# Attention scores of a graph layer: the maximum of two exponentials per source tile instead of one exponential of the maximum

### Which function is being tuned?

```python
h = x @ W
e_src = h @ a_src
e_dst = h @ a_dst
e = jax.nn.leaky_relu(e_src[src] + e_dst[dst], NEG_SLOPE)      # NEG_SLOPE = 0.2
m = jax.ops.segment_max(e, dst, num_segments=n_nodes)
w = jnp.exp(e - m[dst])
z = jax.ops.segment_sum(w, dst, num_segments=n_nodes)
alpha = w / z[dst]
out = jax.ops.segment_sum(h[src] * alpha[:, None], dst, num_segments=n_nodes)
```

### Which lines change?

Instead of the second branch (Identity with a bias) on ACT, add and maximum on DVE and one exponential on ACT, ACT now takes the exponentials of both branches, each with its bias, for every source tile, and DVE takes the maximum of two source tiles (500 columns) in one instruction. The exponential of the first branch goes straight into `e_buf`, that of the second into one of two buffers of two source tiles each. ACT may run two pairs of source tiles ahead of DVE; for the third it waits for the first maximum. It may also only start once `e_buf` has been read for the block before, which `att_ready` says. In layer 1, DVE now reaches the scores of block 0 at query tile 8, in place of 7, and ACT still at tile 7; in layer 2, ACT takes all of them between two copies of the mixer, where it took only the second branches there and the exponential after the second copy.

```diff
--- before.py
+++ after.py
@@ -788,7 +788,7 @@
 
         AT_R = AT_B + D
         row_s, row_1, row_2 = (cut(AT_R + N * n, N) for n in range(3))
-        e2_buf = [cut(AT_R + N * 3 + n * 2 * R, 2 * R) for n in range(4)]
+        e2_two = [cut(AT_R + N * 3 + n * 4 * R, 2, 2 * R) for n in range(2)]
         best = sb("best", [P, T])
         m_sum = sb("m_sum", [P, T])
         m_col = sb("m_col", [P, T])
@@ -817,11 +817,8 @@
                 self.rows_ld = sem(f"first_rows_loaded_l{l}")
                 self.more_ld = sem(f"other_rows_loaded_l{l}")
 
-                self.act_gate = sem(f"act_gate_l{l}")
-                self.dve_gate = sem(f"dve_gate_l{l}")
                 self.slope_ready = sem(f"slope_ready_l{l}")
                 self.score_ready = sem(f"score_ready_l{l}")
-                self.score_exp = sem(f"score_exp_l{l}")
                 self.att_ready = sem(f"att_ready_l{l}")
                 self.z_sum = sem(f"z_summed_l{l}")
                 self.z_mm = sem(f"z_in_psum_l{l}")
@@ -876,35 +873,25 @@
                 nc.vector.scalar_tensor_tensor(cc[:R, 1, :], self.ed[:R], NEG_SLOPE, m_col[:R], ALU.mult, ALU.subtract).then_inc(self.m_step, 1)
 
             def score_act(self, act, b):
-                self.slopes_act(act, b)
-                self.exp_act(act, b)
-
-            def slopes_act(self, act, b):
                 act.wait_ge(self.more_ld if b else self.rows_ld, 16)
-                for j in range(T):
-                    if j % 2 == 0:
-
-                        act.wait_ge(self.score_ready, b * T + (4 if j < 4 else j + 2))
-                        act.sem_inc(self.act_gate, 1)
-                    nc.scalar.activation(e2_buf[j % 4][:R], row_2[:R, b * 2 * R:(b + 1) * 2 * R], ACT.Identity,
-                                         bias=es02[:R, j:j + 1]).then_inc(self.slope_ready, 1)
-
-            def exp_act(self, act, b):
-                act.wait_ge(self.score_ready, b * T + (T + 4))
-                nc.scalar.activation(e_buf[:R], e_buf[:R], ACT.Exp).then_inc(self.score_exp, 1)
+                act.wait_ge(self.att_ready, b + 1)
+                cols = slice(b * 2 * R, (b + 1) * 2 * R)
+                for c in range(T // 2):
+                    if c >= 2 or b:
+                        act.wait_ge(self.score_ready, b * (T // 2) + c - 1)
+                    for j in (2 * c, 2 * c + 1):
+                        nc.scalar.activation(e_buf[:R, j, :], row_1[:R, cols], ACT.Exp, bias=self.es[:R, j:j + 1])
+                        last = nc.scalar.activation(e2_two[c % 2][:R, j % 2, :], row_2[:R, cols], ACT.Exp, bias=es02[:R, j:j + 1])
+                    last.then_inc(self.slope_ready, 1)
 
             def score_dve(self, dve, b):
-                dve.wait_ge(self.more_ld if b else self.rows_ld, 16)
-                dve.wait_ge(self.att_ready, b + 1)
-                for j in range(T):
-                    if j % 2 == 0:
-                        dve.wait_ge(self.slope_ready, b * T + (j + 2))
-                        dve.sem_inc(self.dve_gate, 1)
-                    nc.vector.scalar_tensor_tensor(e_buf[:R, j, :], row_1[:R, b * 2 * R:(b + 1) * 2 * R], self.es[:R, j:j + 1], e2_buf[j % 4][:R],
-                                                   ALU.add, ALU.max).then_inc(self.score_ready, 1)
+                for c in range(T // 2):
+                    dve.wait_ge(self.slope_ready, b * (T // 2) + c + 1)
+                    two = e_buf[:R, 2 * c:2 * c + 2, :]
+                    nc.vector.tensor_tensor(two, two, e2_two[c % 2][:R], ALU.max).then_inc(self.score_ready, 1)
 
             def att_dve(self, dve, b):
-                dve.wait_ge(self.score_exp, b + 1)
+                dve.wait_ge(self.score_ready, (b + 1) * (T // 2))
                 if b:
                     dve.wait_ge(self.y_mm, b * 3)
 
@@ -918,9 +905,11 @@
 
             def first_score_dve(self, dve):
 
-                dve.sem_inc(self.score_ready, 4)
+                self.score_dve(dve, 0)
+
+            def open_scores_dve(self, dve):
+
                 dve.sem_inc(self.att_ready, 1)
-                self.score_dve(dve, 0)
 
             def invert_dve(self, dve, b):
                 dve.wait_ge(self.z_mm, b + 1)
@@ -1483,9 +1472,8 @@
                 for t in (4, 5):
                     store_xa(t)
                 copy_mix_part(1)
-                g2.slopes_act(act, 0)
+                g2.score_act(act, 0)
                 copy_mix_part(2)
-                g2.exp_act(act, 0)
                 for t in range(6, T):
                     store_xa(t)
 
@@ -1631,6 +1619,8 @@
                         dve.wait_ge(g1.best_found, T)
                         g1.shift_dve(dve)
                     if t == SCORE_AT:
+                        g1.open_scores_dve(dve)
+                    if t == ATT_AT - 1:
                         g1.first_score_dve(dve)
                 norm_q(T - 1)
 
@@ -1806,6 +1796,7 @@
                 mix_low_left(0)
                 best_of(9)
                 g2.shift_dve(dve)
+                g2.open_scores_dve(dve)
                 mix_row_sums(1)
                 mix_low_right(0)
                 mix_last_row_sum(1)
```

### Where does the old version spend its time?

The page is one execution under the profiler, slowest core; times in us unless marked ns, Lnnn a source line. Parts: engine busy times, 40 slices in busy tenths (PEclk is TensorE's granted clock), DMA queues, the critical chain, the costliest instruction groups (busy, mean ns, idle before and its releaser), DMA issues.

```text
span 957.8 us, 11268 instructions
## 1 busy us (share of the span) xinstructions
PE 920.9 (96%) x4248; PEld 647.8 (68%) x4248; DVE 605.6 (63%) x1059; ACT 211.3 (22%) x357; POOL 69.3 (7%) x118
## 2 busy tenths in 40 slices
PE   7999999999899999999999989999999999999995
PEld 7565666666555677878778655587877878566663
DVE  2778865662688695655744478676888877662222
ACT  4110132222244323312221100320302111021120
POOL 1110000000000000000000010000000000323231
PEclk9999999999999999999999999999999999999999
DMA  9983400000410241000000194380220318924430
GB/s 292 354 263 99 1 2 1 1 1 2 167 58 33 87 132 50 32 32 3 34 0 34 54 348 187 131 297 19 79 98 1 98 39 326 355 83 131 118 131 31
DMA packets 42885, 100.60 MB, mean 105 GB/s; under 512 B 8004, under 2 KB 18745, under 8 KB 42576
## 3 DMA queue, kind: packets, MB, share of 16 engines
q1 hardware_dynamic: 31360, 63.25, 21.1%
q0 software_dynamic: 4688, 20.87, 6.4%
q10 hardware_dynamic: 6784, 15.75, 4.4%
HBM read 76.59 MB, written 30.15 MB: 111 GB/s over the span
## 4 chain that ended last, share of the span: by engine, by line
PE 62%; DVE 6%; DMA 2%; issue 2%; ACT 2%; SPq 0%; POOL 0%; DVEq 0%; ACTq 0%; POOLq 0%
PE ps L948 27%; PE ps L1010 12%; PE ps L144 6%; PE ps L2290 5%; PE ps L2268 5%; PE ps L966 3%; DMA mem<-mT_d 1%; PE ps L2252 1%; DMA x_d<-mem 1%; PE ps L2098 1%; PE ps L2177 1%; DVE mem L903 1%; DVE mem L865 1%; ACT mem L889 0%; DVE mem L1688 0%
## 5 line engine op out<-in xcount | busy, mean ns | idle before, releaser
L144 PE MATMUL ps<-mem 128*125 128x384 f32 (+1 forms) x816 | 277.6, 490 | 5.2 <-DVE mem L1698 2.7
L948 PE MATMUL ps<-mem 125*128 125x250 f32 x1200 | 256.6, 374 | 2.8 <-DVE mem L1733 1.9
L948 PEld LDWEIGHTS ps<-mem 125*128 125x128 f32 x1200 | 226.6, 189 | 30.6 <-DVE mem L1733 2.5
L144 PEld LDWEIGHTS ps<-mem 128*125 128x125 f32 x816 | 148.6, 188 | 103.9 <-issue 8.9
L1010 PE MATMUL ps<-mem 128*125 128x384 f32 x336 | 112.0, 488 | 0.1
L1010 PEld LDWEIGHTS ps<-mem 128*125 128x125 f32 x336 | 61.8, 187 | 44.0 <-issue 3.1
L889 ACT ACTIVATE mem<-mem,es 125x250 f32<-125x250 f32 x100 | 42.7, 492 | 146.7 <-DVE mem L903 63.7
L2290 PE MATMUL ps<-mem 128*128 x156 | 53.5, 493 | 1.7 <-DVE mem L1996 1.0
L2268 PE MATMUL ps<-mem 128*128 x156 | 52.4, 485 | 0.0
L456 DVE TENSOR_TENSOR mem<-mem 128x2560 f16<-128x2560 f16 (+1 forms) x50 | 50.9, 1078 | 0.0
L917 DVE TENSOR_REDUCE z_part<-mem 125x250 f32<-125x2500 f32 x10 | 45.8, 4578 | 6.4 <-DMA bg_row<-L_ffn_bg 6.3
(11 more groups left out here) (262 smaller groups left out, 948.9 us busy)
## 6 DMA issues: line engine op xcount, KB each, us to landing
mem<-L_ffn_W SPq DMA_DIRECT2D x8, 1152.0 KB, 11.8
mem<-L_gnn_W SPq DMA_DIRECT2D x3, 2304.0 KB, 21.6
x_d<-mem ACTq DMA_DIRECT2D x10, 384.0 KB, 2.3
xa_d<-mem ACTq DMA_DIRECT2D x10, 384.0 KB, 8.2
mem<-x_d POOLq DMA_DIRECT2D x5, 768.0 KB, 11.7
mem<-xa_d SPq DMA_DIRECT2D x10, 384.0 KB, 3.9
mT_d<-mem SPq DMA_DIRECT2D x10, 375.0 KB, 2.6
mem<-mT_d SPq DMA_DIRECT2D x10, 375.0 KB, 7.5
```

Source lines behind the costliest of these rows:

```text
L144: last = nc.tensor.matmul(ps[:R, bank + a, 0:HALF + a * more], lhs[:, k, :], w[:, k, a * HALF:(a + 1) * HALF + a * more], start=(k == 0), ...
L948: last = nc.tensor.matmul(ps[:, n, k % 2 * 2 * R:(k % 2 + 1) * 2 * R], x_all[:R, j, k * P:(k + 1) * P], att[:R, j, :], start=(j == 0), sto ...
```

### How fast was the old version?

| what | value |
| --- | --- |
| time, median of 3 (lowest to highest) | 961.55 us (959.42 to 962.0) |
| the profiled execution: its own time, its span | 959.5 us, 957.8 us |
| PE busy | 920.9 us, 96% of the span |
| DVE busy | 605.6 us, 63% |
| ACT busy | 211.3 us, 22% |
| second branch on ACT (L889), 250 columns | 100 instructions, 42.7 us |
| exponential on ACT (L894), 2500 columns | 10 instructions, 22.9 us |
| add and maximum on DVE (L903), 250 columns | 100 instructions, 41.7 us (20.8 and 20.9) |
| `att` on DVE (L911) | 10 instructions, 2.755 us each |
| `shift_q` on DVE (L1579, L1582, L1584), 768 columns | about 0.95 us each |
| PE from 388 to 545 us, and from 664 to 786 us | busy 157.0 of 157 us, and 121.98 of 122 us |
| PE from 320 to 344 us, and from 600 to 625 us | busy 22.15 of 24 us, and 22.42 of 25 us |
| granted TensorE clock | at least nine tenths of full speed in each of the 40 slices |

### Faster or slower?

Slower: a run takes 0.82% more time than it did.

The changed kernel takes 969.17 us (median of 4, 966.56 to 969.95) beside 960.58 us of the kernel before on the same chip (959.42 to 962.0). The ratio is 1.0082, with a 95% interval of 1.0061 to 1.0102: slower, by about 7.9 us (0.82% of 960.58; the two medians lie 8.6 us apart).

A forecast was written before the change was run, and what follows sets the result against it. The prediction took PE to bound the kernel, with losses only where block 0 is made and a little in layer 2's middle blocks: 961.55 + 4.2 + 0.8 + 0.2 = 966.7 us, range 963.0 to 969.0.

The forecast's parts named there:

- The step that PE bounds the middle blocks: Middle blocks: PE never waits, so replacing 42 us of adds and maxima on DVE by fifty maxima buys nothing.
- The step that ACT stands until the first maximum: Layer 1, block 0: first maximum ends at 337.3, ACT's exponentials about 342.4, PE's tile 7 transposes start 342.9, not 338.43.
- The step that the half projection: Layer 1, block 0: half projection and last transposes behind PE's wait stay, so the aggregation starts about 348.3, not 344.04.
- the forecast 4.2: Layer 1, making of block 0: 4.2 us lost, the aggregation starting at about 348.3 us and not 344.04.
- The step that layer 2's making of block 0 loses 0.8 us: Layer 2, block 0: ACT's three pairs set the pace, copy 1.0 us later, aggregation at 625.5 in place of 624.71.
- The forecast had 0.2 us for this: Layer 2, middle blocks: scores hold DVE about 1.6 us longer, its idle time just absorbs this; 0.2 us in all.
- The way to the other side: Layer 1: query's normalization ahead of the scores ends PE's waits of 1.02 and 0.88 us; 959.7 us; chance of faster 0.08.

### Why was the prediction right, and a third too small?

The change replaced one exponential of ten source tiles' maximum by two exponentials for each source tile and a maximum of pairs of tiles. The forecast was 966.7 us, a loss of 5.2 us on 961.55. The kernel took 969.17 us beside 960.58 us, ratio 1.0082 (1.0061 to 1.0102), a loss of 7.9 us; 969.17 is also just above the upper end of the range, 969.0.

- The main cause, shown: the loss arises where block 0 of layer 1 is made. There ACT stands in the midst of its exponentials until DVE's first maximum, its copy of the transposed query tile 6 comes behind them, and PE waits 5.14 us for that copy and then works at half clock: 6.8 us in all. With that block alone put back into the old form and place, and the other nine blocks in the new form, the kernel took 960.81 us beside 959.6, ratio 1.0012 (0.9999 to 1.0025).
- The step that PE bounds the middle blocks, where fewer microseconds on DVE buy nothing: right. DVE worked 8.8 us less, and the aggregations and products of blocks 1 to 4 kept their 25.36 and 13.66 us in layer 1.
- The step that ACT stands until the first maximum, so that its copy of tile 6, which stands behind the scores in its program, comes late: right. ACT stood 4.98 us; PE waited 5.14 us for the copy, where it had waited 1.02 us for DVE; 5.5 us were forecast. With the copy moved into ACT's idle time this wait vanished, and the kernel took 964.16 us, ratio 1.0048.
- The step that the half projection (twelve instructions, half of the last query tile's product) and the last transposes stay as they are behind that wait: this is the one that failed. It took the full clock for granted. The twelve instructions took 6.68 us, not 4.04, at a granted clock of 0.61 on average from 344.1 to 351.8 us, where the levels are 1.2 and 2.4 GHz; PE had been idle for 5.14 us just before. The aggregation began 8.4 us later than before (352.40 against 344.04), of which 1.6 us came from ahead of the changed code; that leaves 6.8 us in place of the forecast 4.2. With seven products that nobody reads put into the wait, at the same late copy, the half projection took 4.04 us and the kernel 965.26 us, ratio 1.0057. In that trace 4.4 us were lost up to the aggregation, close to the forecast 4.2, so about 2.4 us of the 6.8 were the clock. The Trainium skill, page "TensorE: Matmul & The Clock Gate", Part 1 on the clock gate, says that "the default state is throttled, and activity releases the throttle". The trace agrees: 0.61 behind 5.14 us of idleness, 1.00 where products filled them.
- With the copy moved, the clock fell at the next wait: 3.84 us ahead of the aggregation, which then took 28.34 us and not 25.59. With products in that wait too it was 25.59 again.
- The step that layer 2's making of block 0 loses 0.8 us, since ACT's three last pairs of source tiles set the pace: it lost nothing, 13.91 us from DVE's last step ahead of the scores to the aggregation, against 13.90. The three pairs were priced at 5.0 us from a row of four activations by themselves (1.67 us); twelve in a row took 4.8 us. ACT's copy came 0.5 us later and not 1.0. DVE's last maximum ended 6.7 us behind that step (6.5 before, 7.2 forecast), and its weights began where they had begun (8.90 us behind, against 8.87), as they wait for no exponential any more. One block further, though, DVE came late to the row sums, and PE waited 0.90 us, which it had not done. DVE held the scores of block 1 for 6.2 us against 4.9, and the parameters' transfer that it waits for ahead of them came some 0.9 us later. The forecast had 0.2 us for this, so the two errors all but cancel: 0.8 us in layer 2 in place of 1.0, partly by luck.
- The way to the other side, that the query's normalization ahead of the scores could shorten PE's waits: it did come earlier, but was not what PE waited for. With the maxima back at query tile 7 the normalization was late instead (PE's wait 3.62 us) and the kernel took 967.44 us, ratio 1.0078 (1.0047 to 1.0109), which can't be told from the change.
- Open: forty-eight mixer instructions between the layers took 17.41 us in place of 15.72 in the changed kernel's profile, with the clock at 0.79 for 8 us. Three of six profiles of kernels with the new form have this, the one of before has not. But the profile of before has a slow piece of the same size elsewhere: twelve instructions at 72.56 us took 5.81 us in place of 4.12, with no wait of PE ahead of them, and only three of the seven profiles have that one. So such pieces come and go without the change, and a difference of 1.7 us between two profiles is no evidence by itself. That the change makes them more frequent is not shown, though the changed kernel's four runs have a mean granted clock of 0.990 to 0.993, where the kernel before has 0.994 to 0.997 in thirty runs; the slow half projection explains part of that difference. The Trainium skill, in the same part of the same page, says that the number of slow matmuls differs from run to run of one kernel. The runs agree in kind: the kernel with seven products in the wait had a mean granted clock of 0.998 in three runs and of 0.994 in two.

### What carries over to other kernels?

A busy PE is priced by what its neighbours do in fixed order: before an engine gets a longer piece of work, look for the small copy that stands behind it in the program and that PE waits for. A wait of PE of several microseconds can cost twice, once as idle time and once as the work behind it at half clock; here 5.14 us of waiting were followed by 2.4 us lost to the clock. Work taken off an engine that is not the limit buys nothing; here 8.8 us less on DVE came with a slower kernel.

### What did the runs show of the hardware?

The exponential with a bias from a column, 250 columns, starts every 0.39 us on ACT when several stand in line, though each is recorded with 0.49 us, and so does the Identity; it is not dearer. PE's granted clock was low behind waits of 5.14, 3.84 and 3.62 us, and 1.00 behind waits of 1.02 and 0.91 us. Behind waits of 2.4 to 2.8 us at one and the same point of the program, both were seen: the forty-eight instructions there took 15.72 us in four profiles and 17.41 us in three. The clock was also low once with no wait ahead of it: 0.50 from 74 to 76 us in the kernel before, where PE had been busy since 60 us, last with twenty-four products of two columns; those twelve instructions took 5.8 us in three profiles and 4.1 us in four.
